# Constant products in TensorE's waits of the last stretch, and three process rows of batch 1 as TensorE columns

### What is the reference?

```python
input_acts = gelu(einsum('bsd,nd->bsn', x, input_patterns))          # 2048 patterns
top_input_acts, top_input_idx = top_k(input_acts.mean(axis=1), 256)
input_repr = zeros((B, 2048)).at[brow, top_input_idx].set(top_input_acts)
process_acts = gelu(einsum('bn,pn->bp', input_repr, process_input_weights))   # 1024 rows
top_process_acts, top_process_idx = top_k(process_acts, 128)
process_weights = softmax(top_process_acts)
aggregated = einsum('bk,bkd->bd', process_weights, process_values[top_process_idx])
output_acts = gelu(einsum('bd,od->bo', aggregated, output_input_weights))     # 2048
top_output_acts, top_output_idx = top_k(output_acts, 256)
out = einsum('bk,bkm->bm', top_output_acts, output_patterns[top_output_idx])
x = layernorm(x + out[:, None, :])
```

### What was edited?

Constant products of 256 columns (`stay_warm`) are put between the hops of the last stretch. The last three of the eight process rows of batch 1 are computed by TensorE as columns, from a transposed copy of the weights that is loaded as one transfer, and ScalarE applies the gelu to them straight from PSUM. `chosen` and `output` are cut into other pieces. Four groups of `keep_warm` shrink, from 5, 5, 3 and 12 to 3, 4, 2 and 3. Three waits for loads become one.

```diff
+        ON_PE = 3
+        ON_DVE = (NPROC // P, NPROC // P - ON_PE)
+        procT = sb(c_mem, "procT", [P, NIN // P, ON_PE * P])
...
-            for n in range(B * NP_):
+            for n in range(sum(ON_DVE)):
...
+                if n == PW:
+                    sp.dma_start(procT[:, :, :], proc_wt.rearrange("(q p) c -> p q c", p=P)[:, :, P * ON_DVE[1]:]).then_inc(ld_pt, 16)
...
             def proc_gelu(b):
-                act.wait_ge(pw_used, NP_ * (b + 1))
-                nc.scalar.activation(pact[:, b, :], pacc[:, b, :], ACT.Gelu).then_inc(p_act, 1)
+                w = ON_DVE[b]
+                if w < NP_:
+                    act.wait_ge(pt_mm, 1)
+                    nc.scalar.activation(pact[:, b, w:NP_], M[0][:, 0:NP_ - w], ACT.Gelu).then_inc(p_act, 1)
+                act.wait_ge(pw_used, sum(ON_DVE[0:b + 1]))
+                nc.scalar.activation(pact[:, b, 0:w], pacc[:, b, 0:w], ACT.Gelu).then_inc(p_act, 1)
...
-            keep_warm(5, vbd[:, 0:2, :, :, :].rearrange("p g a h d -> p (g a h d)"))
+            keep_warm(3, vbd[:, 0:2, :, :, :].rearrange("p g a h d -> p (g a h d)"))
...
-            keep_warm(5, ipT[:, 0, 0:G])
+            keep_warm(4, ipT[:, 0, 0:G])
             crossings()
-            keep_warm(3, ipT[:, 0, 0:G])
+            keep_warm(2, ipT[:, 0, 0:G])
             for t in range(TB):
                 warp(t)
-            keep_warm(12, ipT[:, 0, 0:G])
+            keep_warm(3, ipT[:, 0, 0:G])
...
+            def process_columns(r):
+
+                for q in range(NQ):
+                    last = nc.tensor.matmul(M[0][:, r:r + 1], procT[:, q, P * r:P * r + P], kin[:, 1, q:q + 1], start=q == 0, stop=q == NQ - 1)
+                if r == ON_PE - 1:
+                    last.then_inc(pt_mm, 1)
+
+            def stay_warm(n, bank):
+                for i in range(n):
+                    nc.tensor.matmul(bank[:, 0:D], ones[:, :], ipT[:, 0, 0:D], start=True, stop=True)
...
+            stay_warm(1, M[5])
             hop(0, PROC, PASSES)
+            stay_warm(2, M[5])
             hop(1, IN, 0)
-            pe.wait_ge(ld_pv, 16)
-            chosen(0)
-            for n in range(1, 4):
-                hop(1, IN, n)
-            pe.wait_ge(ld_ow, 16)
+            pe.wait_ge(ld_out, 48)
+            chosen(0, 0)
+            hop(1, IN, 1)
+            chosen(0, 1)
+            hop(1, IN, 2)
+            stay_warm(2, M[5])
+            hop(1, IN, 3)
             for n in range(4, PASSES):
                 out_product(0, n - 4, 4)
                 hop(1, IN, n)
+            stay_warm(1, M[5])
             hop(1, IN, PASSES)
             make_row(1, (0, 1))
             hop(0, OUT, 0)
             make_row(1, (2, 3))
             hop(0, OUT, 1)
+            pe.wait_ge(ld_pt, 16)
+            pe.wait_ge(a_gelu, 4 * NQ)
+            process_columns(0)
             hop(0, OUT, 2)
+            process_columns(1)
+            process_columns(2)
+            stay_warm(4, M[1])
             most(1)
             hop(1, PROC, 0)
+            stay_warm(1, M[1])
             hop(1, PROC, 1)
             for n in range(2, PASSES - 1):
+                stay_warm(1, M[1])
                 hop(1, PROC, n)
+                stay_warm(1, M[1])
                 hop(0, OUT, n + 1)
+            stay_warm(1, M[1])
             hop(1, PROC, PASSES - 1)
             hop(0, OUT, PASSES)
             hop(1, PROC, PASSES)
-            chosen(1)
+            stay_warm(1, M[1])
+            chosen(1, 0)
+            chosen(1, 1)
+            stay_warm(1, M[1])
             out_product(1, 0, 1)
-            pe.wait_ge(ld_op, 16)
+            output(0, 0, 4)
             for n in range(PASSES):
                 hop(1, OUT, n)
-                output(0, n, PASSES)
+                if n < 6:
+                    output(0, 4 + 2 * n, 6 + 2 * n)
+                else:
+                    stay_warm(2, M[1])
             hop(1, OUT, PASSES)
-            output(1, 0, 1)
+            output(1, 0, NQ)
...
-            process(1, range(1, NP_))
+            process(1, range(1, ON_DVE[1]))
             proc_values(1)
```

More of the change, by code:

```diff
@@ L30, in decoder @@
 def decoder(nc, x, x_t, ctx_in, ctx_back, ctx_t, w_qkv_t, w_out_t, w_r_t, w_k_t, w_v_t, mu_r, mu_k, gate_w_t, value_w_t, gamma, beta,
-            in_pat_t, proc_w, proc_v, out_w_t, out_pat, out, wave_d, wave_r):
+            in_pat_t, proc_w, proc_wt, proc_v, out_w_t, out_pat, out, wave_d, wave_r):
     B, L, D = x.shape
@@ L257, in decoder @@
         row_cp, en_mm, zc_ok, z_mm = sem("row_cp"), sem("en_mm"), sem("zc_ok"), sem("z_mm")
-        ld_ip, ld_ow, ld_pv, ld_op = sem("ld_ip"), sem("ld_ow"), sem("ld_pv"), sem("ld_op")
+        ld_ip, ld_out = sem("ld_ip"), sem("ld_out")
         ld_pw = [sem(f"ld_pw{i}") for i in range(6)]
         pw_used = sem("pw_used")
-        a_mm, a_gelu, row_mm, row_sb, kin_ok = (sem(n) for n in ("a_mm", "a_gelu", "row_mm", "row_sb", "kin_ok"))
+        a_mm, a_gelu, row_mm, row_sb, kin_ok, ld_pt, pt_mm = (sem(n) for n in ("a_mm", "a_gelu", "row_mm", "row_sb", "kin_ok", "ld_pt", "pt_mm"))
         hop_in = [sem(f"hop_in{b}") for b in range(B)]
@@ L391, in _ @@
                     sp.dma_start(RR[p0:p0 + RC, k, 1:L + 1], every_third(wave_r, a, 2 if k == 3 else k)).then_inc(rr_ld[k], 16)
-            sp.dma_start(owT[:, :], out_w_t).then_inc(ld_ow, 16)
-            sp.dma_start(pv[:, :, :], rows(proc_v)).then_inc(ld_pv, 16)
-            sp.dma_start(op[:, :, :], rows(out_pat)).then_inc(ld_op, 16)
-            for n in range(B * NP_):
+            sp.dma_start(owT[:, :], out_w_t).then_inc(ld_out, 16)
+            sp.dma_start(pv[:, :, :], rows(proc_v)).then_inc(ld_out, 16)
+            sp.dma_start(op[:, :, :], rows(out_pat)).then_inc(ld_out, 16)
+            for n in range(sum(ON_DVE)):
                 if n == 0:
                     sp.wait_ge(pm[5], NT)
+                if n == PW:
+                    sp.dma_start(procT[:, :, :], proc_wt.rearrange("(q p) c -> p q c", p=P)[:, :, P * ON_DVE[1]:]).then_inc(ld_pt, 16)
                 if n >= PW:
@@ L969, in behind, with chosen @@
                     most(job[1])
-            def chosen(b):
+            def chosen(b, part):
                 pe.wait_ge(wt_ok, b + 1)
-                nc.tensor.matmul(TP[b][:, 32:32 + NP_], ones[:, :], wt[:, b, :], start=True, stop=True)
-                for r in range(NP_):
+                if part == 0:
+                    nc.tensor.matmul(TP[b][:, 32:32 + NP_], ones[:, :], wt[:, b, :], start=True, stop=True)
+                for r in range(NP_ // 2 * part, NP_ // 2 * (part + 1)):
                     last = nc.tensor.matmul(TP[b][:, 40:41], pv[:, r, :], wt[:, b, r:r + 1], start=r == 0, stop=r == NP_ - 1)
-                last.then_inc(tot_mm, 1)
+                if part == 1:
+                    last.then_inc(tot_mm, 1)
+            def process_columns(r):
[6 more added lines that the diff above has]
+                    nc.tensor.matmul(bank[:, 0:D], ones[:, :], ipT[:, 0, 0:D], start=True, stop=True)
             def out_product(b, part, of):
@@ L985, in out_product, with output @@
                     last.then_inc(oa_mm, 1)
-            def output(b, part, of):
+            def output(b, q0, q1):
                 pe.wait_ge(ko_ok, b + 1)
-                for q in range(NQ // of * part, NQ // of * (part + 1)):
+                for q in range(q0, q1):
                     a = kept[:, b, q:q + 1]
@@ L993, in output @@
                                             op[:, q, :], start=q == 0, stop=q == NQ - 1)
-                if part == of - 1:
+                if q1 == NQ:
                     last.then_inc(f_mm, 1)
@@ L1519, in proc_values @@
             def proc_values(b):
-                dve.wait_ge(p_act, b + 1)
+                dve.wait_ge(p_act, 2 * b + 1)
                 V.tensor_reduce(pmax[:, b:b + 1], pact[:, b, :], AX.X, ALU.max).then_inc(mx_ok, 1)
@@ L1640 @@
         "L0_ffn_mu_r", "L0_ffn_mu_k", "L1_attn_gate_W_t", "L1_attn_value_W_t", "L1_attn_gamma", "L1_attn_beta", "L1_ffn_input_patterns_t",
-        "L1_ffn_process_input_weights", "L1_ffn_process_values", "L1_ffn_output_input_weights_t", "L1_ffn_output_patterns"]
+        "L1_ffn_process_input_weights", "L1_ffn_process_input_weights_t", "L1_ffn_process_values", "L1_ffn_output_input_weights_t", "L1_ffn_output_patterns"]
 _TURNED = ["L0_attn_Wqkv", "L0_attn_Wout", "L0_ffn_W_r", "L0_ffn_W_k", "L0_ffn_W_v", "L1_attn_gate_W", "L1_attn_value_W",
-           "L1_ffn_input_patterns", "L1_ffn_output_input_weights"]
+           "L1_ffn_input_patterns", "L1_ffn_process_input_weights", "L1_ffn_output_input_weights"]
 def build(nc, arrays_of):
```

### What does the profiler show before the change?

How to read it: one execution, slowest core, us unless ns; L and a number is a source line. 1 busy time by engine, 2 the same in 40 slices (tenths; PEclk the granted TensorE clock), 3 DMA queues, 4 the chain that set the end, 5 groups by cost and what they waited for, 6 DMA issues and landing times.

```text
span 791.2 us, 7633 instructions
## 1 busy us (share of the span) xinstructions
PE 568.2 (72%) x2028; PEld 322.5 (41%) x2029; DVE 524.3 (66%) x1646; ACT 212.7 (27%) x537; POOL 66.5 (8%) x115
## 2 busy tenths in 40 slices
PE   8996899998899999968400000579999999750672
PEld 4333777665444444433100000545454444450651
DVE  3976857959177989882399969247050367579477
ACT  1754142522333333335200000200433443311000
POOL 1000111001000000017200000201020000000002
PEclk9998997999999999989755555569999999755587
DMA  9800000000000000001651255000043028011003
GB/s 304 269 1 1 0 1 1 0 1 1 0 1 0 0 1 0 1 0 32 97 140 24 42 112 178 2 1 0 1 177 142 0 92 333 0 42 65 0 1 106
DMA packets 30222, 42.97 MB, mean 54 GB/s; under 512 B 13964, under 2 KB 25536, under 8 KB 27492
## 3 DMA queue, kind: packets, MB, share of 16 engines
q1 hardware_dynamic: 29868, 41.63, 17.3%
q10 hardware_dynamic: 312, 0.85, 0.5%
HBM read 35.58 MB, written 6.90 MB: 54 GB/s over the span
## 4 chain that ended last, share of the span: by engine, by line
PE 49%; DVE 34%; issue 9%; ACT 3%; DVEq 2%; DMA 1%; POOL 1%; SPq 0%; POOLq 0%; ACTq 0%
PE PS L668 32%; DVE Rw L1325 4%; PE PS L718 3%; DVE acc L1298 3%; DVE stat L1061 3%; DVE Rw L1321 2%; PE PS L983 2%; PE PS L873 2%; DVEq L419 2%; DVE pr L1294 2%; DVE X L1090 1%; PE PS L697 1%; PE PS L877 1%; DVE above L1462 1%; PE PS L660 1%
## 5 line engine op out<-in xcount | busy, mean ns | idle before, releaser
L668 PE MATMUL PS<-XT,gateT 128*128 128x512 f32 x288 | 124.3, 592 | 0.7 <-issue 0.7
L668 PE MATMUL PS<-XT 128*128 128x512 f32 x256 | 113.0, 598 | 0.6 <-ACT XT L508 0.6
L882 PE MATMUL PS<-iotaf,ones 1*128 x52 | 15.0, 355 | 121.2 <-DVE Zi L1384 111.8
L452 POOL TENSOR_TENSOR rstd<-ve,nhalf 128x4 f32<-128x4 f32 x28 | 34.0, 1214 | 587.1 <-DVE ve L1066 587.1
L668 PEld LDWEIGHTS PS<-XT,gateT 128*128 128x128 f32 x288 | 54.4, 190 | 68.5 <-issue 68.5
L668 PEld LDWEIGHTS PS<-XT 128*128 128x128 f32 x256 | 47.0, 190 | 55.5 <-issue 55.3
L586 ACT ACTIVATE gs<-PS 128x512 f32<-128x512 f32 x72 | 43.0, 597 | 87.9 <-PE PS L668 85.7
L882 PEld LDWEIGHTS PS<-iotaf,ones 1*128 1x128 f32 x52 | 12.9, 306 | 124.1 <-issue 124.1
L638 ACT ACTIVATE PS<-PS 128x512 f32<-128x512 f32 x64 | 37.2, 582 | 75.1 <-PE PS L668 75.1
L1294 DVE TENSOR_TENSOR pr<-gs,Vh 128x512 f32<-128x512 f32 x64 | 43.7, 686 | 16.9 <-ACT gs L586 16.9
L508 ACT COPY XT<-PS 128x256 f32<-128x256 f32 x80 | 27.2, 373 | 84.5 <-PE PS L661 83.7
(11 more groups left out here) (231 smaller groups left out, 961.2 us busy)
## 6 DMA issues: line engine op xcount, KB each, us to landing
pwt_sb<-fn_process_input_weights SPq DMA_DIRECT2D x16, 1024.0 KB, 6.9
gateT<-in_L_attn_gate_W_t SPq DMA_DIRECT2D x1, 2304.0 KB, 11.2
XT<-in_x_t SPq DMA_DIRECT2D x4, 512.0 KB, 7.7
X<-in_x SPq DMA_DIRECT2D x1, 2048.0 KB, 14.3
XT<-n_L_ffn_input_patterns_t SPq DMA_DIRECT2D x1, 2048.0 KB, 13.5
op<-in_L_ffn_output_patterns SPq DMA_DIRECT2D x1, 2048.0 KB, 17.7
out<-X SPq DMA_DIRECT2D x4, 512.0 KB, 3.0
wave_d<-bigt SPq DMA_DIRECT2D x1, 1728.0 KB, 15.0
```

The source lines that it names most:

```text
L452: nc.gpsimd.tensor_tensor(rstd[:, 4 * g:4 * g + 4], ve[:, 4 * g:4 * g + 4], nhalf[:, :], ALU.pow).then_inc(made, 1)
L668: last = nc.tensor.matmul(dst, a, b_, start=i == 0, stop=i == len(parts) - 1)
L882: last = nc.tensor.matmul(KB[:, r:r + 1], ones[0:1, :], iotaf[:, bass.ds(z, 1)], start=True, stop=True)
```

### How fast was the old version?

| what | value |
|---|---|
| time, median of 3 runs | 793.51 us (790.53 to 794.8) |
| the profiled execution: its own time, and its span | 792.89 us, 791.2 us |
| busy: PE, DVE, ACT, POOL | 568.2, 524.3, 212.7, 66.5 us |
| chain that ended last, by engine | PE 49%, DVE 34%, issue 9%, ACT 3% |
| of that chain, `keep_warm` (L718) | 3% |
| granted clock, 560 to 680 us | 1.00 |
| granted clock, 710 to 750 us | 0.50 |

### Faster or slower?

Run time went down by 1.2%.

| | median | lowest to highest | ratio to before, 95% interval |
|---|---|---|---|
| before | 793.18 us (4 runs) | 790.53 to 794.80 | |
| changed | 783.68 us (4 runs) | 782.11 to 785.99 | 0.988 (0.9859 to 0.9901) |

The change makes the kernel 9.5 us faster, or 1.2%. The profiled execution of the changed kernel took 785.99 us, with a span of 784.3 us, 6.9 us under the span of before.

The account below looks back on a forecast made before the run. TensorE was taken as the limit from the turns until 680 us, then mostly at half clock; 8 + 2.5 + 1 + 3.5 + 1.5 + 2 = 18.5 us gave 775 us, range 766 to 784.

Parts of the forecast that it names:

- cutting the constant products ahead of the turns: Twelve constant products before the turns cut to three: turns follow VectorE directly, TensorE is the limit until 680, 8 us gained.
- The slower case of the prediction: Clock stays at half, columns end 6 us late, a dozen fillers cost 11 us, turns lose the clock: 796 us; slower: 0.02.
- The shortened start: Start of the kernel: counted as nothing, because its loads are as late as the fillers.
- `chosen(0)` in two halves: Last stretch: splitting `chosen(0)` lets a hop go after half its 16 products, 2.5 us gained.
- Process rows as columns: Three process rows off VectorE remove 6.6 us; TensorE gets 96 products and becomes the later one, so 2 us remain.
- `chosen(1)` and `out_product(1)`: Last stretch: their 48 one-column products, 10.5 us, would halve at full clock; counted as 3.5 us gained.
- Hops and row making: Last stretch, where fillers should hold the high clock for parts: 1 us gained in hops and row making.
- the first output products: Last stretch: the first output products, 2.05 us for four, give 1.5 us.

### Why was the prediction right about the direction and wrong about the sum?

The prediction was 775 us, a gain of 18.5 us: 8 us from cutting the constant products ahead of the turns, and 10.5 us from the last stretch. The measured gain is 9.5 us. The first part held; the second came to nothing. The measured 783.68 us lies 0.3 us inside the forecast's upper bound of 784 us. That was luck: it fell inside by the width of the range, as more than half of the forecast gain did not come.

Counts of one-column and output products below are of matmul records, two to a float32 product; constant products and fillers are counted as products.

**The main cause of the measured gain** is the cut from twelve constant products to three, ahead of the turns. VectorE had the tiles ready at 546.8 us, while the constant products ran to 551.8, and TensorE was the limit from the first input product to the last. With this cut alone the kernel took 786.91 us against 792.59, so 5.7 us less (4.0 to 8.2 by the interval). Its first input product came 7.42 us earlier, counted from the ends of the walked paths, and from there to the end it took 235.40 us against 235.42. In the whole change, with the two smaller cuts before it, the first input product came 8.08 us earlier. The slower case of the prediction, in which the turns lose the clock, did not occur: it stayed at 1.00 from 540 to 560 us. All the rest of the change without the cuts took 792.79 us, the same as before.

**The shortened start**, counted as nothing, shows no gain in the traces: the first real products moved from 9.96 to 9.26 us, and then waited 0.97 us for their data, but the paths ended no earlier (523.77 us against 522.82).

**`chosen(0)` in two halves**, counted as 2.5 us: the mechanism held, the size a little less. From the eighth PROC hop of batch 0 to the second IN hop of batch 1 it is 5.60 us in place of 7.79, so 2.19 us, of which 1.94 us are left at the second OUT hop. Without any fillers in the last stretch the first figure is 6.02 us, and with the fillers but all four groups of `keep_warm` as before it is 6.10; in both the clock fell before `chosen(0)` or right at its start. So about 1.7 us come from the split, and the rest from the clock, which in the changed kernel fell only 0.5 us into `chosen(0)`.

**Process rows as columns**, counted as a gain of 2 us: this step has the wrong sign. The prediction saw that one-column products would leave the clock at half and that the 96 would take about 21 us; they took 20.76 us (6.97 + 13.79). It expected a gain to remain all the same, and had no term for the search behind them: the third OUT hop stands behind the first 32 of them, which stops VectorE for 3.47 us, and VectorE then waits 4.91 us for the last 64. Up to the row maximum the stretch loses 1.61 us: it enters the columns 1.94 us ahead of before, counted from the eighth PROC hop of batch 0, and leaves them 0.33 us ahead. The kernel without fillers gives the same 1.61 us against the eight rows on VectorE: its second OUT hop comes 1.51 us ahead of before, and its first PROC hop of batch 1 comes 0.10 us behind. The four fillers ahead of the first PROC hop cost another 1.47 us, for which the prediction had no term. With the rows back on VectorE that hop came 2.84 us earlier; the whole kernel took 782.93 us, which its runs can't tell from 783.68.

**`chosen(1)` and `out_product(1)`**, counted as 3.5 us: mis-sized. The fillers did hold the clock at 1.00 from 723 to 734 us, but it fell 0.8 us after the start of `chosen(1)`. From the start of `chosen(1)` to VectorE's first use of the output activations it took 11.28 us in place of 11.95: 0.67 us. The price at either level was foreseen rightly: the first five of the 16 products with the process values, at 1.00, start 0.11 us apart, and those at 0.50 start 0.21 us apart. But the 32 of `out_product(1)` all ran at half clock (6.84 us, against 6.99 before). The Trainium skill ("TensorE: Matmul & The Clock Gate", "LDWEIGHTS (loading the stationary operand)") says that a weight load takes its number of columns divided by 1.2, in nanoseconds. For 128 columns that is an estimate of 107 ns. The spacing of these products, each with its load, agrees with it at the full clock (0.11 us) and is twice that at half clock (0.21 us), where the measurement decides. A single load shows as 0.33 us in the trace (mean of the 96 loads of the columns), as loads overlap, so it is the spacing that is compared.

**Hops and row making**, 1 us, and **the first output products**, 1.5 us: next to nothing. VectorE sets the pace of the hops of PROC and OUT (busy 10.05 of 11 us at full clock): 14.86 us from the first PROC hop of batch 1 to `chosen(1)`, against 15.11. The output products still began at half clock, and eight of them (3.71 us) now stand ahead of the first OUT hop, which waits 1.08 us; what the faster passes behind it win is spent there (15.50 us from VectorE's first use of the output activations to the last choice, against 15.44).

Behind the eighth PROC hop of batch 0 these steps add up: 1.94 for `chosen(0)`, less 1.61 for the columns and 1.47 for the four fillers, plus 0.25, 0.67 and less 0.06 for the rest, is 0.28 us lost; the 0.24 us of the two stretches, but for 0.04 us behind the last choice.

What stays open: the difference of the medians, 9.5 us (7.9 to 11.2 by the interval), is larger than the 7.85 us that the two traces show behind the ends of the paths. The time up to there scattered between 520.9 and 525.2 us over six traces, and one trace of each kernel can't say whether the change moved it. Nor was any of the three smaller cuts of constant products run alone. By the medians all four cuts together are worth 9.1 us (792.79 less 783.68) and the large one 5.7; the traces show 0.66 us (8.08 less 7.42) for the two cuts just before it and nothing for the one at the start. Whether the rest is scatter or the start is not shown.

### What carries over to other kernels?

A filler is worth only what it speeds up behind it, so look at which engine ends last in the wait that it fills: where VectorE sets the pace a faster TensorE clock buys almost nothing, and where the filler itself is the last to end, cutting it is the gain. Before moving work to an idle engine, price it at the clock that the rows show for that very form of work, and look at what stands behind it in the same queue. And check the reach of a faster clock by the first stretch that needs it: here it was gone 0.8 us into the work that could have used it.

### What did the runs show of the hardware?

A TensorE that is busy without a break did not get its full clock back: 16.00 of 16.00 us with one-column products, and 23.94 of 24.00 us in the kernel without fillers (mostly the same products), left it at 0.50. Constant products of 256 columns, each ahead of a hop, kept it at 1.00 with 7.80 of 11.00 us busy.

The same instructions of the last stretch took 111.18 us in one kernel and 112.56 in another, which differed only in earlier constant products. In the second the clock had fallen about 0.5 us before `chosen(1)` began, and not 0.8 us after, so that its 16 records took 3.55 us in place of 3.09. That is 0.46 of the 1.38 us; the one-column products of `chosen(1)` had not started when the clock fell, and what made it fall there is not shown.

One-column products with their 128-column weight loads start 0.11 us apart at the full clock (the first of `chosen(1)` in the changed kernel) and 0.21 us apart at half.
